# Attention 0's value products in f16 passes with low parts by VectorE, and six expert weight pieces split in the drain

**Profile.** How to read it: one execution, slowest core, us unless ns; L and a number is a source line. 1 busy time by engine, 2 the same in 40 slices (tenths; PEclk the granted TensorE clock), 3 DMA queues, 4 the chain that set the end, 5 groups by cost and what they waited for, 6 DMA issues and landing times. The chain is left out here.

```text
span 1765.1 us, 45643 instructions
## 1 busy us (share of the span) xinstructions
PE 1664.3 (94%) x13674; PEld 1235.4 (70%) x13674; DVE 1253.3 (71%) x2682; ACT 1082.6 (61%) x3187; POOL 911.7 (52%) x1272
## 2 busy tenths in 40 slices
PE   3899999999999999999997989999999599999799
PEld 1577777777777777777776546666666588888477
DVE  6687878787877778787775844444444588887766
ACT  4678777876777777776775553333333377767343
POOL 4677777676767677676762021221220476675100
PEclk8899999999999999999999999999999799999899
DMA  5010202020111101010120641111111111111011
GB/s 189 14 40 20 63 20 63 20 57 19 39 29 29 35 23 39 19 39 22 36 64 10 203 136 59 59 58 60 58 58 46 55 56 47 51 53 32 1 37 60
DMA packets 108658, 88.98 MB, mean 50 GB/s; under 512 B 48128, under 2 KB 99008, under 8 KB 108576
## 3 DMA queue, kind: packets, MB, share of 16 engines
q1 hardware_dynamic: 102096, 70.20, 13.6%
q0 software_dynamic: 6480, 17.70, 3.4%
HBM read 61.77 MB, written 26.08 MB: 50 GB/s over the span
## 5 line engine op out<-in xcount | busy, mean ns | idle before, releaser
L1049 ACT ACTIVATE score<-score,nb,rqT 128x128 f32<-128x128 f32 x512 | 224.2, 447 | 1.5 <-DVE nb L850 1.4
L1458 POOL DMA_INDIRECT e_rows<-y,index x67 | 63.3, 944 | 249.8 <-PE e_turn_x L1486 249.8
L463 POOL TENSOR_TENSOR q<-q 128x512 f32<-128x512 f32 x128 | 159.0, 1274 | 19.6 <-DVE q L828 19.6
L867 DVE TENSOR_TENSOR attnT_lo<-outp,attnT_hi 128x512 f16<-128x512 f32 x128 | 87.8, 686 | 94.0 <-ACT attnT_hi L1063 94.0
L1562 ACT ACTIVATE e_iThi<-e_turn_i 128x512 f16<-128x512 f32 x71 | 42.4, 597 | 169.6 <-PE e_turn_i L1494 169.6
L679 PE MATMUL outp<-wo_hi,attnT_hi 128*128 128x256 f16 x512 | 139.9, 273 | 1.5 <-DVE attnT_lo L867 1.4
L679 PE MATMUL outp<-wo_hi,attnT_lo 128*128 128x256 f16 x512 | 139.6, 273 | 0.0
L679 PE MATMUL outp<-wo_lo,attnT_hi 128*128 128x256 f16 x512 | 139.6, 273 | 0.0
L646 PE MATMUL score<-kT,qT 128*128 128x128 f32 x1024 | 135.6, 276 | 0.0
L669 PE MATMUL outp<-PT,v 128*128 128x256 f32 x512 | 131.8, 380 | 3.8 <-DVE attnT_lo L867 3.8
L646 PEld LDWEIGHTS score<-kT,qT 128*128 128x128 f32 x1024 | 127.4, 192 | 1.7
(11 more groups left out here) (336 smaller groups left out, 5350.0 us busy)
## 6 DMA issues: line engine op xcount, KB each, us to landing
sorted<-e_result SPq DMA_DIRECT2D x71, 128.0 KB, 1.7
split_b_stage<-in_e_w SPq DMA_DIRECT2D x16, 512.0 KB, 4.6
raw<-rope_tables SPq DMA_DIRECT2D x192, 32.0 KB, 2.0
xt<-in_x SPq DMA_DIRECT2D x32, 128.0 KB, 2.3
ctx<-in_ctxT SPq DMA_DIRECT2D x32, 128.0 KB, 2.2
xres<-in_x SPq DMA_DIRECT2D x32, 128.0 KB, 2.1
y<-yn SPq DMA_DIRECT2D x32, 128.0 KB, 1.8
split_b_stage<-in_e_wo SPq DMA_DIRECT2D x8, 512.0 KB, 4.1
```

The lines of the kernel that those rows point to most:

```text
L463: pool.tensor_tensor(y, y, z, ALU.add).then_inc(po_add, 1)
L867: dve.tensor_tensor(attnT[1][:, part, w // 2, :], outp[:, :].rearrange("p (h s) -> p h s", h=2 * GROUP), attnT[0][:, part, w // 2, :], ALU ...
L1049: i = act.activation(part, part, ACT.Exp, bias=nb[:, w % 2, m:m + 1], scale=rqT[:, w // 2, pair:pair + 1], accum_out=es[:, w % 2, m:m + 1])
L1458: pool.indirect_dma_start(rows[:, t % SLOTS, :], None, y1, bass.IndirectOffsetOnAxis(ap=index[:, t:t + 1], axis=0)).then_inc(rows_in[t % S ...
```

**Timings so far.**

| what | value |
|---|---|
| median of 3 runs | 1769.15 us |
| the profiled execution's own time | 1766.89 us |
| its span | 1765.1 us |
| mean granted clock of TensorE, share of full | 0.978 |
| TensorE busy in the span | 94% |
| VectorE busy in the span | 71% |
| ScalarE busy in the span | 61% |
| GpSimd busy in the span | 52% |
| 400 to 600 us (attention 0): TensorE / VectorE / ScalarE busy | 200.00 / 155.25 / 147.50 us |
| first weight piece split in the drain to the routing's first step | 960.1 to 971.7 us |
| routing's first step to the first transposition of the experts | 971.7 to 1039.8 us |

**Computes.**

```python
# layer 0, attention (x is layer-normed; kv_in is the context and x)
q = rope(rms_norm(x @ Wq.T)); k = rope(rms_norm(kv_in @ Wk.T)); v = kv_in @ Wv.T
probs = softmax(q @ k.T * SCALE)
x = x + tanh(g) * ((probs @ v) @ Wo.T)
# layer 0, experts (top 2 of 8, hidden width 512)
h = silu(y @ w0[e]) * (y @ w1[e]);  x = x + tanh(g) * sum_e combine[e] * (h @ wo[e])
# layer 1: attention with 16 heads of width 16, then 12 experts (hidden width 32)
```

**Patch.** In attention 0 the values and the turned probabilities become pairs of f16 tiles. ScalarE writes the high parts (the probabilities times 256, the values times the weights' scale, both undone in `turned_out` and `low_out`), VectorE writes the low parts (`low_P`, four times a tile, and `low_values`, twice), and TensorE makes each product in three f16 passes instead of one f32 product. Waits on the turned probabilities go to VectorE's `dv_PT`. The first 6144 columns of the experts' `w0` (six pieces of 1024) get the memory of attention 0's projection weights and are split in the drain in place of layer 1's; layer 1's six pieces are loaded and split in the first steps of `experts0`, which are unrolled. In `route0` 18 pieces are left, four comparisons become one, the buffers are two deep instead of three, VectorE takes every second piece from 13 on instead of 15, and a piece's subtraction comes after every third pick instead of every second.

```diff
-        v = sb("v0", [P, NB, KV0 * HD0])
+        v = [sb(f"v0_{h}", [P, NB, KV0 * HD0], F16) for h in ("hi", "lo")]
...
-        PT = sb("PT0", [P, 2, PAIRS, P])
+        PT = [sb(f"PT0_{h}", [P, 2, PAIRS, P], F16) for h in ("hi", "lo")]
+        PSCALE = 256.0
+        OUT = 1.0 / (PSCALE * WSCALE)
...
                 elif before[0] == "v":
-                    pe.wait_ge(ac_v, turn(2, t, int(before[1]) + 1))
+                    pe.wait_ge(dv_PT, turn(6, t, int(before[1]) + 1))
...
             def turn_P(p, w):
                 pe.wait_ge(dv_norm, this(8, p, 2 * w + 2))
-                pe.wait_ge(ac_PT, this(4, p, w) if w >= 1 else last(4, p, 4))
+                pe.wait_ge(dv_PT, this(6, p, w + 2) if w >= 1 else last(6, p, 6))
...
             def weigh_v(p, w, c):
                 b = w // 2
-                pe.wait_ge(ac_PT, this(4, p, w + 1))
...
-                    pe.wait_ge(ac_v, this(2, p, 2))
+                    pe.wait_ge(dv_PT, this(6, p, 2))
...
                 for k in range(2):
                     g = 2 * (w % 2) + k
-                    i = pe.matmul(outp[:, k * 256:(k + 1) * 256], v[:, b, g * HD0:(g + 1) * HD0],
-                                  PT[:, w % 2, 2 * k:2 * k + 2, :], start=True, stop=True)
+                    for n, (left, right) in enumerate(((0, 0), (0, 1), (1, 0))):
+                        i = pe.matmul(outp[:, k * 256:(k + 1) * 256], v[left][:, b, g * HD0:(g + 1) * HD0],
+                                      PT[right][:, w % 2, 2 * k:2 * k + 2, :], start=n == 0, stop=n == 2)
                 i.then_inc(pe_out, 1)
...
             def low_out(p, w):
                 dve.wait_ge(ac_out, this(4, p, w + 1))
                 part = slice(2 * GROUP * (w % 2), 2 * GROUP * (w % 2 + 1))
-                dve.tensor_tensor(attnT[1][:, part, w // 2, :], outp[:, :].rearrange("p (h s) -> p h s", h=2 * GROUP),
-                                  attnT[0][:, part, w // 2, :], ALU.subtract).then_inc(dv_lo, 1)
+                dve.scalar_tensor_tensor(out=attnT[1][:, part, w // 2, :],
+                                         in0=outp[:, :].rearrange("p (h s) -> p h s", h=2 * GROUP), scalar=OUT,
+                                         in1=attnT[0][:, part, w // 2, :], op0=ALU.mult,
+                                         op1=ALU.subtract).then_inc(dv_lo, 1)
+
+            def low_P(p, w):
+                dve.wait_ge(ac_PT, this(4, p, w + 1))
+
+                dve.wait_ge(pe_out, this(5, p, w - 1) if w >= 2 else last(5, p, 3 + w))
+                dve.scalar_tensor_tensor(out=PT[1][:, w % 2, :, :], in0=turnB[:, :].rearrange("p (m q) -> p m q", m=PAIRS),
+                                         scalar=PSCALE, in1=PT[0][:, w % 2, :, :], op0=ALU.mult,
+                                         op1=ALU.subtract).then_inc(dv_PT, 1)
+
+            def low_values(t, b):
+                dve.wait_ge(ac_v, this(2, t, b + 1))
+                dve.tensor_tensor(v[1][:, b, :], bank[BANK[f"v{b}"]][:, :], v[0][:, b, :], ALU.subtract).then_inc(dv_PT, 1)
...
                     table(0)
                     normalize(p, 0)
+                    low_values(p, 0)
+                    low_values(p, 1)
...
@@ -918,12 +938,15 @@
                     normalize(p, 1)
                 if t is not None:
                     rotate(t, "k0")
+                if p is not None:
+                    low_P(p, 0)
                 if c is not None:
                     standard_y(c)
                 if t is not None:
                     rotate(t, "k1")
                     rotate(t, "q2")
                 if p is not None:
+                    low_P(p, 1)
                     maximum(p, 2)
                     maximum(p, 3)
                     low_out(p, 0)
@@ -943,12 +966,14 @@
                     sum_squares(t, 1)
                 if p is not None:
                     table(1)
+                    low_P(p, 2)
...
                 if t is not None:
                     sum_squares(t, 0)
                 if p is not None:
                     table(2)
                     table(3)
+                    low_P(p, 3)
                     low_out(p, 3)
...
             iteration(None, NT - 1, NT - 2)
-            split.low_scaled(dve, ALL)
-            iteration(None, None, NT - 1)
+            split.low_scaled(dve, ALL, ALL + 4)
+            residual(NT - 1)
+            standard_y(NT - 1)
+            split.low_scaled(dve, ALL + 4)
+            keep_logits(NT - 1)
...
-                act.activation(v[:, b, :], bank[BANK[f"v{b}"]][:, :], ACT.Copy, scale=1.0 / WSCALE).then_inc(ac_v, 1)
+                act.activation(v[0][:, b, :], bank[BANK[f"v{b}"]][:, :], ACT.Copy).then_inc(ac_v, 1)
...
-                act.activation(PT[:, w % 2, :, :], turnB[:, :].rearrange("p (m q) -> p m q", m=PAIRS),
-                               ACT.Copy).then_inc(ac_PT, 1)
+                act.activation(PT[0][:, w % 2, :, :], turnB[:, :].rearrange("p (m q) -> p m q", m=PAIRS),
+                               ACT.Copy, scale=PSCALE).then_inc(ac_PT, 1)
...
-                               ACT.Copy).then_inc(ac_out, 1)
+                               ACT.Copy, scale=OUT).then_inc(ac_out, 1)
...
-    FROM = 14
+    FROM = 12
...
-        DEEP = 3
+        DEEP = 2
...
             for r in range(R):
                 if r >= DEEP:
                     dve.wait_ge(pe_pick, r - DEEP + 1)
+                dve.tensor_tensor(here[:, r % DEEP, :, :], consts["count"][:, 0:P].unsqueeze(1).broadcast_to([P, 4, P]),
+                                  place_of[:, r * 4:r * 4 + 4].unsqueeze(2).broadcast_to([P, 4, P]), ALU.is_equal)
                 for q in range(4):
                     b = r * 4 + q
-                    dve.tensor_scalar(here[:, r % DEEP, q, :], consts["count"][:, 0:P], place_of[:, b:b + 1], None,
-                                      ALU.is_equal)
                     i = dve.tensor_scalar(token[:, r % DEEP, q, :], consts["count"][:, 0:J], tile_of[:, b:b + 1],
                                           consts["token"][:, b:b + 1], ALU.is_equal, ALU.mult)
                 i.then_inc(dv_pick, 1)
...
                 pick(r)
-                if r % 2 == 1 and i < M:
+                if r % 3 == 2 and i < M:
...
             step(0, 0, 0, True, False, True)
-            with engine.Fori(0, J // 2 - 1) as n:
+            for n in range(len(parts) // 2):
+                step(n * 2 + 1, n, 1, True, True, True, 2 * n)
+                step(n * 2 + 2, n + 1, 0, True, True, True, 2 * n + 1)
+            with engine.Fori(len(parts) // 2, J // 2 - 1) as n:
                 step(n * 2 + 1, n, 1, True, True, True)
                 step(n * 2 + 2, n + 1, 0, True, True, True)
...
+            for k, (src, _, _) in enumerate(parts):
+                sp.dma_start(stage[k][:, :], src).then_inc(later.landed, 16)
...
+                if part is not None:
+                    act.wait_ge(later.landed, later.LOADED)
+                    act.activation(parts[part][1], stage[part][:, :], ACT.Copy, scale=WSCALE).then_inc(ac_part, 1)
...
+                if part is not None:
+                    dve.wait_ge(ac_part, part + 1)
+                    dve.scalar_tensor_tensor(out=parts[part][2], in0=stage[part][:, :], scalar=WSCALE,
+                                             in1=parts[part][1], op0=ALU.mult, op1=ALU.subtract)
...
+        sizes = {"wk0": DC * KV0 * HD0, "wq0": DC * H0 * HD0, "wv0": DC * KV0 * HD0, "wo0": H0 * D}
+        shared = pairs(top, shared=sum(sizes.values()))["shared"]
...
+        w0 = tuple(y[:, 0:E0 * DC * F0] for y in shared)
+        early = sizes["wk0"] + sizes["wq0"] + sizes["wv0"]
+        attention0(nc, NT, a, rope_dram, context_dram, w["wq0"], w["wk0"], w["wv0"], w["wo0"], jobs(w),
+                   [(a["e0_w0"][:, 0:early], *(y[:, 0:early] for y in w0))], constants, const_in, ident, X, y1, logits)
         tgates = sb("tgates", [P, 4])
...
-            w = pairs(st, e0_w0=E0 * DC * F0, e0_w1=E0 * DC * F0, e0_wo=E0 * FC * D)
+            w = pairs(st, e0_w1=E0 * DC * F0, e0_wo=E0 * FC * D)
+            rest = [(a["e0_w0"][:, early:], *(y[:, early:] for y in w0))]
             rows = st.enter_context(nc.sbuf_tensor("e0_rows", [P, 4, D], F32))
             rows_in = [st.enter_context(nc.semaphore(f"e0_rows_in{k}")) for k in range(4)]
-            route0(nc, NT, J, logits, consts, dest, weight, expert, index, jobs(w), ident, y1, rows, rows_in)
-            experts0(nc, NT, J - 1, y1, w["e0_w0"], w["e0_w1"], w["e0_wo"], expert, index, ident, sorted0, later, rows, rows_in)
+            route0(nc, NT, J, logits, consts, dest, weight, expert, index, rest + jobs(w), ident, y1, rows, rows_in)
+            experts0(nc, NT, J - 1, y1, w0, w["e0_w1"], w["e0_wo"], expert, index, ident, sorted0, later, rows, rows_in,
+                     jobs(layer1))
```

More of the change, by code:

```diff
@@ L295, in attention0 @@
         dv_lo = sem("dv_lo")
+        dv_PT = sem("dv_PT")
         dv_x1 = sem("dv_x1")
@@ L658, in weigh_v @@
                 b = w // 2
```

(21 more changed lines are left out.)

**After the run.** Run time went up by 6.3%.

The changed kernel takes 1881.6 us (median of 4 runs, 1878.89 to 1882.53) against 1769.09 for the kernel before in the same comparison: ratio 1.063, 95% interval 1.061 to 1.065, so 6.3% slower. The forecast was 1862, range 1812 to 1895. The profiled span is 1876.1 us against 1765.1.

| stage | before, us | after, us | difference |
|---|---|---|---|
| start to the first residual (X) of attention 0 | 90.4 | 94.5 | +4.1 |
| ten residuals on, rope-table steps among them | 290.7 | 331.4 | +40.7 |
| twenty more, no table steps | 564.4 | 626.8 | +62.4 |
| to the last residual (end of the drain) | 21.0 | 27.4 | +6.4 |
| last residual to routing's first step | 5.3 | 5.3 | 0.0 |

What follows compares the result with a forecast made beforehand. It took TensorE, never idle, and VectorE's full stretch to bound attention 0: 1769 + 93 (tiles) + 12 (rope tables) + 3 (drain) - 12 (routing) + 1 (small weights) = 1866; it predicted 1862 us, range 1812 to 1895.

Steps and rivals of the forecast that it cites:

- What bounds the stage: Attention 0's middle tiles: TensorE never idles; VectorE runs back to back from residual to first sum of squares, slack only after.
- The gain of the passes: Attention 0's value products: six f16 passes span 0.82 us against 1.03 in f32, each of four per tile giving back 0.2.
- The loss per tile: Attention 0: late products lose 1.9 and 1.4 us, passes return 0.2; 3.1 us a tile, times 30 is 93.
- The first late low part: Block 2's low part, after the sum of squares, ends near 511.7 where the product started at 509.79: 1.9 us late.
- 4.0 us between the two late products: Blocks 2 and 3: 1.5 us to the subtraction, then 0.6 + 1.2 + 0.7, against 2.63 before: 1.4 more.
- The inside of the push: Low parts of blocks 0 and 1 push VectorE's full stretch about 0.9 us; the score wait absorbs 0.3 of 1.2.
- Rope-table steps: Attention 0: table steps ahead of both late low parts add an estimated 12 us.
- Start and drain: Ends of attention 0: the drain adds 3 us; no term for the start.
- Routing: Routing stage: six pieces fewer and four comparisons of 280 ns become one, an estimated 12 us saved.

**Why the prediction was right.**

The main cause of the 6.3% is that TensorE waits twice in each tile (128 tokens) of attention 0, 1.45 us each, for low parts that VectorE reaches late in its fixed order, because each stands behind a sum of squares of 1.2 us. Moving these two low parts ahead of the sums, with all work kept, took the kernel from 1881.6 to 1798.0 us. A low part here is the f16 remainder that the f16 high part leaves of a block of turned probabilities; VectorE makes one for each of a tile's four blocks, and the block's product with the values needs it.

- **What bounds the stage: right.** The prediction read attention 0 as a stage in which TensorE never idles and VectorE is full from the residual to the end of the first sum of squares, with slack only behind it. The mean busy share of VectorE, 78% in a middle stretch, hides this. After the change TensorE waits 2.9 us a tile for low parts.
- **The gain of the passes: right, a little high.** 0.2 us for each of four products was forecast. Without the probabilities' low parts, but with all passes and the values' low parts, the tile is 27.60 us, 0.65 shorter than before where 0.8 was forecast.
- **The loss per tile: right, 3.12 us against 3.1.** The first late low part was forecast to end 17.7 us behind the residual and ended 17.57 behind it; 4.0 us between the two late products were forecast, 4.04 measured.
- **What the loss consists of.** All four low parts cost 3.77 us a tile. Leaving out the two early ones brings back 1.16: they push the full stretch by 1.0 us. Leaving out the late ones as well brings back 2.61. Operations of the same size in the late places, for which nothing waits, cost nothing: tile 27.59 us, 1750.7 us in all. So the late pair costs by being waited for and the early pair by its place in the full queue. TensorE's own starts give the same sum. Against the kernel without these low parts, each late product starts 1.61 us later behind the work ahead of it (2.05 for 0.44 us, 2.50 for 0.89), the 1.45 us of idle time among it. The other 0.5 us are 0.38 around the transposition of the standardised y, which VectorE now delivers later, and 0.12 ahead of the transposition of k. The prediction counted along VectorE's queue instead, which sets when the third product starts, so they need no term of their own there.

```profile
587.55 0.44 PE L692 MATMUL turnA<-ident,yn 128*128 128x128 f32 x2 [0.15 <-DVE yn L906]
```

- **The inside of the push: the balance right, its two parts not.** It was put at 1.2 us of work less 0.3 of absorbed waiting, 0.9 in all, and the trace has 0.88. But standardising y on VectorE also grew from 0.40 to 0.98 us, because it now met GpSimd's addition (the last part shows it), so 0.9 was absorbed and 0.6 came on top: two errors that cancel, and in so far luck.
- **Rope-table steps: right, a little high.** 12 us were forecast on top; the first ten tiles lost 40.7 us where ten middle ones lose 31.2, so about 9.5.
- **Start and drain: mis-sized.** 3 us were forecast for the drain and nothing for the start. The last step of the drain grew by 6.4 us and the first residual came 4.1 us later. With only the weights' half of the change, value products as before, the drain step is unchanged at 20.97 us; with the whole change but the probabilities' low parts it is 21.85. So the drain's share is mostly the low parts'. Moving the two late ones does not bring it back, it stays at 27.25, and what it consists of was not taken apart. The first residual came at 94.5 us, with the two late low parts moved at 91.1, without any at 90.1. So the start's share goes mostly with the low parts too, as far as one profiled execution of each can say: with the weights' half alone it came at 92.3.
- **Routing: the step that missed.** 12 us saved were forecast, from six pieces fewer and four comparisons made one. The stage got 4.9 us shorter, and with only the weights' half of the change the kernel is only 2.8 us faster (ratio 0.998, interval 0.997 to 1.000). The forecast took a pick, one of the routing's 16 rounds of comparisons and table products, to follow VectorE's work. But in the kernel before TensorE was busy in all 29.3 us in which it made the picks' products, and VectorE was the one that waited, 3.9 us in all: less work for VectorE could not shorten this. A pick took 1.97 us before (3.93 for two and a weight piece) and takes 1.95 now (5.85 for three and a piece), though there are fewer pieces between. The big comparison has 0.69 us instead of four times 0.28, but with buffers two deep VectorE waits up to 1.23 us for TensorE in front of it in the steady rounds, 8.2 us in all, and TensorE then waits for VectorE's pick, 4.0 us in all where it waited for none before. What the comparison saved went into these waits. Before, and then after:

```profile
994.00 0.29 DVE L1303 TENSOR_SCALAR r_here<-count,r_place_of 128x128 f32<-128x128 f32 x1 [1.16 <-PE r_table L1380]
...
997.93 0.29 DVE L1303 TENSOR_SCALAR r_here<-count,r_place_of 128x128 f32<-128x128 f32 x1 [0.46 <-PE r_table L1380]
```

```profile
1119.54 0.69 DVE L1329 TENSOR_TENSOR r_here<-count,r_place_of 128x512 f32<-128x512 f32 x1 [1.23 <-PE r_table L1408]
1120.15 0.99 DVE L1333 TENSOR_SCALAR r_token<-count,r_tile_of,token 128x72 f32<-128x72 f32 x4
...
1121.19 1.11 PE L1408 MATMUL r_table<-r_token,r_here 128*128 128x72 f32 x8 [0.80 <-DVE r_token L1333]
```

The timeline of the changed kernel shows VectorE's wait in front, the four small operations behind, and TensorE's wait for them. That a third buffer would bring the time back was not tried.

The forecast of 1862 was 19.6 us short: 4 because it was set under its own sum of 1866, about 7 from routing, 4 from the start, 3.4 from the drain, 1.2 from attention 1 and 0.6 from the 30 tiles, less 2.5 that the table steps cost under their forecast; about 1.5 is what the medians (112.5 us apart) differ by more than the profiled spans (111.0).

**What to carry to other kernels.**

Before work goes to an engine with idle time, find where in the tile that time lies: 22% of VectorE's time was free here, but hardly any of it between the residual and the third product: 0.9 us of a tile could be absorbed there. A producer belongs in its engine's order ahead of any long operation whose result is needed later; two moved operations were worth 84 us. Before work is taken off an engine, look which engine the others wait for in that stage: in the routing it was TensorE, and the work was taken off VectorE. Price a new wait as the end of the queue in front of it plus the operation, against the moment at which the bounding engine wants the result.

**What the runs showed of the hardware.**

**A VectorE operation can stretch until a GpSimd one is through.** Standardising y took 0.40 us before and 0.98 after. The timelines of VectorE and GpSimd, before and then after:

```profile
497.33 0.40 DVE L888 TENSOR_SCALAR yn<-X,mv_y,rstd_y 128x256 f32 x1
...
497.49 1.38 POOL L463 TENSOR_TENSOR k<-k 128x512 f32<-128x512 f32 x1 [1.20 <-DVE k L828]
```

```profile
586.08 1.27 POOL L466 TENSOR_TENSOR k<-k 128x512 f32<-128x512 f32 x1 [1.20 <-DVE k L832]
...
586.51 0.98 DVE L906 TENSOR_SCALAR yn<-X,mv_y,rstd_y 128x256 f32 x1
```

After, GpSimd's addition had started 0.43 us earlier; it ends at 587.35 and VectorE's operation at 587.49. Before, VectorE's came first and took 0.40 us, and GpSimd's addition took 1.38 us instead of 1.27. With the early low parts left out VectorE's operation takes 0.40 us again. By the Trainium skill, page "SBUF — State Buffer", section "Who interferes with whom", VectorE and GpSimd share a pair of SBUF ports that one instruction holds to its end, and a tensor_scalar can need it. The traces agree in both orders as to which of the two is stretched; how long each is held up can't be read to a tenth of a microsecond, as spans on GpSimd are rough.

**Whether the operands lie in PSUM or SBUF decides the same thing.** The low parts that read PSUM and SBUF started at 585.92 and 589.82, beside GpSimd's additions from 586.08 and 589.78, and took 0.68 and 0.67 us; an operation put in a low part's place, of the same shape but with both inputs in SBUF, took 1.73 beside the same addition, and 0.68 in most places behind the sums of squares. (Its second input was also f32 and not f16; the two were not told apart.) By the Trainium skill, in the same section of "SBUF — State Buffer", a VectorE instruction with two SBUF inputs contends with a GpSimd instruction that reads SBUF, and one with a single SBUF input does not; the runs agree. An operation that stands in for another in an experiment should therefore read from the same memories.
